# The v projection of a fused four-layer kernel: two full float32 products per pair of sequences, or three products of high and low parts

## The chip, the cores and the metric

The kernel runs on one core of one Trainium2 chip, as one launch. The metric is the device time in microseconds (us) of that core. A profiled execution has a span, from its first to its last instruction, that is a little shorter than its device time.

## The reference

64 sequences of 64 tokens with 256 features pass through four layers: a choice of three small networks per sequence, an adapter with one of 16 experts per sequence, an attention block with a feed-forward network, and a mixture of eight experts. The change lies in the attention block, in the third line of this cut:

```python
x = _ln(src) * (1.0 + scale) + shift
q, k = (x @ Wq + bq), (x @ Wk + bk)        # both in heads of 16
v = (x @ Wv + bv).reshape(B, S, 16, 16).transpose(0, 2, 1, 3)
scores = einsum('bhqd,bhkd->bhqk', q / 4, k) + attention_bias
probs = softmax(where(src_mask, -inf, scores))
ctx = einsum('bhqk,bhkd->bhqd', probs, v)
```

All inputs and weights are float32.

## The kernel before

The first layer runs first, on 18 tiles of four sequences (the functions `r_...`; some 25 to 250 us of the span); the first ten of its rounds are written out one by one, and set-up work for the later layers is put between them by the tables `setup` of each engine. Then come eight groups of eight sequences (512 tokens), in a software pipeline of four streams: A (adapter, and q, k and v), B (attention), D (feed-forward) and C (routing). The table `ORDER` (lines 58 to 61) gives the order of the steps within a round; every engine goes through it with its own functions. A round works on stream A of group i, B of group i-1, D of group i-2 and C of group i-3. Rounds 0 to 3 are written out, rounds 4 to 7 are a loop. From some 1010 us on, 71 tiles go through the experts.

Stream A ends with `A.q`, `A.k`, `A.v0` and `A.v1`. The scaled input stands as `xmT` (features on partitions, two halves of 128, 512 tokens), and VectorE has split it into `thigh` (rounded to the type float32r) and `tlow` (what is left, also float32r). For q and k the weights are split as well, in `whigh` and `wlow`, and `in_parts` makes six matmuls of each product: high by high, high by low, low by high, each for two halves of 128 features. A matmul of float32 by float32 takes two records in the trace (a weight load and a stream each); one of float32r by float32r takes one.

v is done by `a_v` (line 718). Here tokens are the stationary operand and the weight is the moving one: a unit v0 to v3 is one PSUM bank with two pairs of sequences. For seven of the eight pairs the two sequences are neighbours, and line 727 multiplies 128 tokens at once: two matmuls in float32, `xmT` by `wv`, 256 columns. The eighth pair is sequences 7 and 0, and line 731 makes four matmuls of 64 tokens for it. ScalarE copies each unit out of its bank into `vbd` (its `a_v`); TensorE's next round begins with `A.x1`, whose two units take the banks of v2 and v3. `ua.wait_free` waits until a bank's last unit was read.

The weights q and k are split during the first layer: ScalarE's `high` (line 1257) copies them into `whigh` after round 6 (`setup_qk`), VectorE subtracts after round 7 (line 1872). `w_split` counts finished splits.

Of the kernel before, what the change touches and what calls it, by code (L numbers as in the profile page):

```python
# [23 lines left out]
F32R = mybir.dt.float32r  # L24
# [8 lines left out]
B, S, D = 64, 64, 256  # L33
P = 128
DC = D // P
GB = 8
# [4 lines left out]
FF = 1024  # L41
FC = FF // P
# [147 lines left out]
def build(nc, t):  # L190

    ctx = ExitStack()
    with ctx:
        def sb(name, shape, dt=F32, of=ctx):
            return of.enter_context(nc.sbuf_tensor(name, shape, dt))
# [3 lines left out]
        def sem(name):  # L199
            if name not in sems:  # L200
                sems[name] = ctx.enter_context(nc.semaphore(name))
            return sems[name]
# [93 lines left out]
        gsb = lambda name, shape, dt=F32: sb(name, shape, dt, groups)  # L296
# [29 lines left out]
        w2raw0 = cut(0, 2560, [10, D], r_raw)  # L326
        early = gsb("early", [P, NE * FC * D])

        whigh, wlow = (gsb(n, [P, 12 * D], F32R) for n in ("whigh", "wlow"))
        both = lambda a, n: [w[:, a * D:a * D + 2 * n].rearrange("p (k n) -> p k n", k=2) for w in (whigh, wlow)]  # L330
        wq, wk, wf1 = both(0, D), both(2, D), both(4, FF)
        downT = gsb("downT", [P, DC, A1])
        upT = gsb("upT", [A1, D])
        expT = gsb("expT", [A1, ND + 1, A1])
# [2 lines left out]
        wv, wo = (wat[:, k * 512:(k + 1) * 512].rearrange("p (k n) -> p k n", k=2) for k in range(2))  # L337
# [3 lines left out]
        thigh, tlow = (gsb(n, [P, DC, GT], F32R) for n in ("thigh", "tlow"))  # L341
        xmT = gsb("xmT", [P, DC, GT])
# [37 lines left out]
        w2low, w2high = (sb(n, [P, NE * FC, D], F32R) for n in ("w2low", "w2high"))  # L380
        w2all = w2raw[:, :].rearrange("p (e n) -> p e n", n=D)
        w1slot = [sb(f"w1slot{k}", [P, DC, FF]) for k in range(2)]
        b2rows = sb("b2rows", [P, NE, D])
        hid = sb("hid", [P, 2, FC, P])
        hid_h, hid_l = (sb(n, [P, 2, FC, P], F32R) for n in ("hid_h", "hid_l"))
        xs = sb("xs", [P, 2, DX])
        xsT = sb("xsT", [P, 2, D])
        ys = sb("ys", [P, 2, D])
# [4 lines left out]
        raw_qk = [xres[:, 2 * k:2 * k + 2, :] for k in range(2)]  # L393
# [242 lines left out]
        def _(pe):  # L636
            mm = nc.tensor.matmul

            def dense(u, i, name, pairs, rows=P, cols=slice(0, GT)):

                u.wait_free(pe, i, name)
                o = u.bank(name)[0:rows, cols]
                for k, (a, b) in enumerate(pairs):
                    last = mm(o, a, b, start=(k == 0), stop=(k == len(pairs) - 1))  # L644
                u.fill(last)

            def in_parts(w, x, c):


                return [(a[:, k, ck(c)], b[:, k, :]) for a, b in ((w[0], x[0]), (w[0], x[1]), (w[1], x[0]))  # L650
                        for k in range(2)]
# [54 lines left out]
            def a_q(i):  # L706
                if ready0(i):
                    pe.wait_ge(sem("l2_loaded"), 16 * len(W_L2))
                    pe.wait_ge(sem("w_split"), 6)
                pe.wait_ge(sem("xm_ready"), i + 1)  # L710
                for c in range(2):
                    dense(ua, i, f"q{c}", in_parts(wq, (thigh, tlow), c))
# [5 lines left out]
            def a_v(i, units):  # L718


                for n in units:
                    ua.wait_free(pe, i, f"v{n}")
                    for h, b in enumerate(v_seqs(n)):
                        o = ua.bank(f"v{n}")[:, h * D:(h + 1) * D]
                        for k in range(2):
                            if b + 1 < GB:
                                last = mm(o, xmT[:, k, b * S:(b + 2) * S], wv[:, k, :], start=(k == 0), stop=(k == 1))  # L727
                        if b + 1 == GB:
                            for j, bj in enumerate((b, 0)):
                                for k in range(2):  # L730
                                    last = mm(o[j * S:(j + 1) * S, :], xmT[:, k, bj * S:(bj + 1) * S], wv[:, k, :],
                                              start=(k == 0), stop=(k == 1))
                    ua.fill(last)
# [72 lines left out]

            def d_f1(i, chunks):
                if ready0(i):
                    pe.wait_ge(sem("w_split"), 7)
                pe.wait_ge(sem("h3_split"), i + 1)  # L810
                for f in chunks:
                    dense(ua, i + 2, f"f{f}", in_parts(wf1, (dhigh, dlow), f))
# [30 lines left out]
            def c_rk(i):  # L843
# [3 lines left out]
                for n in range(TT + 1):  # L847
# [3 lines left out]
                    if n < TT:  # L851
                        last = mm(o, upper[:, :], picked[:, n, :], start=(n == 0), stop=True)
                ub.fill(last)

            steps = {"A.x1": a_x1, "A.dn": a_dn, "A.ex": a_ex, "A.up": a_up, "A.r1": a_r1, "A.x2": a_x2, "A.q": a_q,
                     "A.k": a_k, "A.v0": lambda i: a_v(i, (0, 1)), "A.v1": lambda i: a_v(i, (2, 3)),
                     "B.s0": lambda i: b_s(i, 0), "B.s1": lambda i: b_s(i, 1), "B.p0": lambda i: b_p(i, 0),
                     "B.p1": lambda i: b_p(i, 1), "B.t0": lambda i: b_t(i, 0), "B.t1": lambda i: b_t(i, 1),
                     "B.o": b_o, "B.r2": b_r2, "D.h3": d_h3,
                     **{f"D.f1{n}": (lambda i, k=k: d_f1(i, (2 * k, 2 * k + 1))) for k, n in enumerate("abcd")},  # L860
                     "D.f2a": lambda i: d_f2(i, 0), "D.f2b": lambda i: d_f2(i, 1), "D.r3": d_r3,
                     "C.h4": c_h4, "C.lg": c_lg, "C.hr": c_hr, "C.rk": c_rk}
# [161 lines left out]
            for c in range(DC):  # L1024
                for k in range(2):
                    last = mm(PS[:, c:c + 1], wo[:, k, ck(c)], col("L2_cond_bv", k), start=(k == 0), stop=(k == 1))
# [81 lines left out]
        def _(act):  # L1108
            def acts(out, src, func, **kw):
                return nc.scalar.activation(out, src, func, **kw)  # L1110
# [146 lines left out]
            def high(w, whole):  # L1257
                return acts(w[0], whole, ACT.Copy)
# [12 lines left out]
            def setup_qk():  # L1271
                act.wait_ge(sem("l2_loaded"), 16 * len(W_L2))
                high(wq, raw_qk[0]).then_inc(sem("w_high"), 1)
                high(wk, raw_qk[1]).then_inc(sem("w_high"), 1)

            def setup_f1():
                act.wait_ge(sem("wf1_loaded"), 16)
                high(wf1, raw(0, FF)).then_inc(sem("w_high"), 1)
# [47 lines left out]
            def r_round(t_, k):  # L1326
# [7 lines left out]
                r_mid(t_, k)  # L1334

            setup = {3: setup_ada, 6: setup_qk, 7: setup_f1, 9: setup_sty}
            setup_w()
            act.wait_ge(sem("tcls_ready"), 1)
# [63 lines left out]
        def _(v):  # L1402
# [464 lines left out]
                    r_down(t_ - 1, 1 - k)  # L1867

            def setup_qk():
                for n, (w, whole) in enumerate(((wq, raw_qk[0]), (wk, raw_qk[1]))):  # L1870
                    v.wait_ge(sem("w_high"), n + 5)
                    tt(w[1], whole, w[0].bitcast(F32), ALU.subtract).then_inc(sem("w_split"), 1)

            def setup_f1():
                v.wait_ge(sem("w_high"), 7)
                tt(wf1[1], raw(0, FF), wf1[0].bitcast(F32), ALU.subtract).then_inc(sem("w_split"), 1)

            setup = {0: (setup_l1,), 1: (lambda: setup_ex(0),), 2: (lambda: setup_ex(1), setup_angles),
                     3: (setup_bsel, setup_emb), 4: (setup_ada,), 5: (lambda: setup_sty(0),),
                     6: (lambda: setup_sty(1),), 7: (lambda: setup_sty(2), setup_qk),  # L1880
                     8: (lambda: setup_sty(3), setup_f1), 9: (lambda: setup_sty(4),)}
            setup_slots()
            setup_w1()
# [61 lines left out]
            e, start, idle, src = (plan[k] for k in ("e", "start", "idle", "src"))  # L1945
# [274 lines left out]
```

## Time and profile before

| | |
|---|---|
| device time, three runs | 1514.39, 1514.42, 1519.97 us |
| profiled execution: device time | 1514.43 us |
| profiled execution: span | 1512.6 us |
| mean granted TensorE clock | 0.913 of 2.4 GHz |
| TensorE busy | 1244.1 us (82%) |
| VectorE / ScalarE / GpSimd busy | 853.0 / 626.3 / 551.4 us |

The engines' names in the rows: PE is TensorE's stream of matmuls, PEld its weight loads, DVE is VectorE, ACT ScalarE, POOL GpSimd. A record of a matmul lasts from its begin to its modelled end, and the next one begins before that; what a matmul costs in a row of them is the distance from start to start. ScalarE's activations stand under the helper's line 1110 and are told apart by their tiles.

### The profile page before, as it was taken

How to read it: one execution, taken by the hardware profiler on the slowest of the kernel's cores; microseconds unless marked ns; L12 is line 12 of the kernel's file. 1: busy time of each engine (PE TensorE's matmuls, PEld its weight loads, DVE VectorE, ACT ScalarE, POOL GpSimd, SP SyncE). 2: the span in 40 equal slices, each digit the busy share in tenths (PEclk: the TensorE clock that was granted, in tenths of full speed). 3: DMA queues.
4: the chain of work that ended last, by engine and by line, in shares of the span. 5: the costliest groups of instructions: out<-in, count | busy, mean ns of one | idle time of the engine just before them, and what ended most of it. 6: DMA issues, size and time to landing. Idle time of an engine off the chain costs nothing.

```text
span 1512.6 us, 33342 instructions
## 1 busy us (share of the span) xinstructions
PE 1244.1 (82%) x9974; PEld 1047.6 (69%) x9975; DVE 853.0 (56%) x2148; ACT 626.3 (41%) x1338; POOL 551.4 (36%) x638
## 2 busy tenths in 40 slices
PE   3698783476989998989898888139999999999993
PEld 3687783254666665657575655129999999999993
DVE  6677773344558576675848462655454454454451
ACT  3355541143646473727373633513333333333331
POOL 4577781222314251524243412622233233233231
PEclk9899996588999999999899998559999999999997
DMA  7311114011303030302121015146666666666664
GB/s 175 90 43 48 40 46 101 4 44 27 71 1 85 19 95 9 92 12 83 28 70 42 29 63 203 70 123 203 207 196 187 206 196 187 206 199 185 206 199 131
DMA packets 152217, 159.57 MB, mean 105 GB/s; under 512 B 81248, under 2 KB 130904, under 8 KB 151960
## 3 DMA queue, kind: packets, MB, share of 16 engines
q1 hardware_dynamic: 133160, 133.09, 28.9%
q0 software_dynamic: 13616, 17.78, 5.7%
q10 hardware_dynamic: 5376, 7.87, 1.8%
q8 instruction: 36, 0.59, 0.2%
q14 instruction: 29, 0.24, 0.1%
HBM read 130.97 MB, written 31.92 MB: 108 GB/s over the span
## 4 chain that ended last, share of the span: by engine, by line
PE 62%; DVE 11%; POOL 4%; issue 4%; ACT 3%; DMA 1%; SPq 1%; POOLq 0%; DVEq 0%; ACTq 0%
PE banks_b L1075 13%; PE banks_a L644 11%; PE banks_a L1062 9%; PE banks_b L1062 8%; PE banks_a L820 5%; PE banks_a L727 3%; PE banks_b L644 2%; PE banks_b L765 2%; PE banks_b L836 2%; PE banks_b L752 1%; DVE more L1559 1%; ACT early L1110 1%; POOL rows_in L2083 1%; PE banks_a L1050 1%; PE banks_b L744 1%
## 5 line engine op out<-in xcount | busy, mean ns | idle before, releaser
L1075 PE MATMUL banks_b<-w2high,hid_h 128*128 x568 | 166.5, 293 | 0.0
L1075 PE MATMUL banks_b<-w2high,hid_l 128*128 x568 | 160.5, 283 | 0.0
L1075 PE MATMUL banks_b<-w2low,hid_h 128*128 x568 | 160.4, 282 | 0.0
L1110 ACT ACTIVATE hid<-banks_a,b1c 128x128 f32<-128x128 f32 x288 | 82.4, 369 | 183.7 <-PE banks_a L1062 183.7
L1110 ACT ACTIVATE hid<-banks_b,b1c 128x128 f32<-128x128 f32 x280 | 80.1, 368 | 150.2 <-PE banks_b L1062 150.2
L1062 PE MATMUL banks_a<-xsT,w1slot 128*128 128x128 f32 x1152 | 136.0, 277 | 3.3 <-DMA w1slot<-L_cond_exp_w 3.3
L2182 POOL DMA_INDIRECT sums<-ys,idxc x71 | 117.1, 1649 | 56.0 <-POOL idxc L2179 51.3
L1062 PEld LDWEIGHTS banks_a<-xsT,w1slot 128*128 128x128 f32 x1152 | 133.3, 194 | 3.6 <-issue 3.6
L1062 PE MATMUL banks_b<-xsT,w1slot 128*128 128x128 f32 x1120 | 130.8, 275 | 0.0
L1062 PEld LDWEIGHTS banks_b<-xsT,w1slot 128*128 128x128 f32 x1120 | 128.2, 192 | 0.0
L820 PE MATMUL banks_a<-late,wff 128*128 128x512 f32 x256 | 123.9, 641 | 1.5 <-ACT early L1110 1.5
L2179 POOL CAST idxc<-sc 128x1 uint32 (+1 forms) x71 | 13.3, 188 | 271.6 <-DMA sums<-ys,idxc 251.8
L1075 PEld LDWEIGHTS banks_b<-w2low,hid_h 128*128 128x128 f32 x568 | 108.6, 191 | 0.0
L1075 PEld LDWEIGHTS banks_b<-w2high,hid_l 128*128 128x128 f32 x568 | 108.5, 191 | 0.0
L1075 PEld LDWEIGHTS banks_b<-w2high,hid_h 128*128 128x128 f32 x568 | 108.3, 191 | 0.0
L2070 POOL TENSOR_TENSOR sc<-sc,smx 128x1024 f32<-128x1024 f32 x32 | 60.2, 1901 | 131.8 <-DVE smx L1494 131.8
L1971 DVE COPY xsT<-banks_a 128x256 f32<-128x256 f32 x71 | 30.2, 426 | 137.8 <-PE banks_a L1050 137.8
L820 PEld LDWEIGHTS banks_a<-late,wff 128*128 128x128 f32 x256 | 51.7, 207 | 63.0 <-issue 60.4
L1985 DVE TENSOR_TENSOR hid_l<-hid,hid_h 128x512 fp32r<-128x512 f32 x142 | 91.3, 684 | 0.0
L2083 POOL DMA_INDIRECT rows_in<-hrow,idx x64 | 67.4, 1053 | 40.6 <-issue 21.5
L1995 DVE TENSOR_TENSOR ys<-banks_b,b2rows 128x256 f32<-128x256 f32 x71 | 30.2, 425 | 82.9 <-issue 43.5
L1110 ACT ACTIVATE late<-banks_a,colv 128x512 f32<-128x512 f32 x80 | 54.2, 707 | 53.0 <-PE banks_a L644 51.4
(378 smaller groups left out, 2991.0 us busy)
## 6 DMA issues: line engine op xcount, KB each, us to landing
w1slot<-L_cond_exp_w SPq DMA_DIRECT2D x71, 1024.0 KB, 4.9
early<-fside_Bx16xSxS SPq DMA_DIRECT2D x64, 256.0 KB, 4.0
xs<-rows_in SPq DMA_DIRECT2D x71, 129.0 KB, 4.5
w2raw<-L_cond_exp_w SPq DMA_DIRECT2D x8, 1024.0 KB, 12.3
r_ins<-x SPq DMA_DIRECT2D x72, 64.0 KB, 2.1
early<-x1n SPq DMA_DIRECT2D x8, 512.0 KB, 3.9
sums<-xres SPq DMA_DIRECT2D x8, 512.0 KB, 4.4
x1n<-xmT ACTq DMA_DIRECT2D x36, 64.0 KB, 2.0
```

Source lines behind the costliest of these rows:

```text
L644: last = mm(o, a, b, start=(k == 0), stop=(k == len(pairs) - 1))
L727: last = mm(o, xmT[:, k, b * S:(b + 2) * S], wv[:, k, :], start=(k == 0), stop=(k == 1))
L765: last = nc.tensor.transpose(ub.bank(f"pt{duo}{k}")[:, m * P:(m + 1) * P], sc[:, n // 8, 2 * (n % 8):2 * (n % 8) + 2, :].rearrange("p a b ...
L820: last = mm(ua.bank(f"g{c}"), wf2[:, k, ck(c)], fT[:, k, :], start=(k == 0), stop=(k == FC - 1))
L836: last = mm(ub.bank("lg")[:, n * NE:(n + 1) * NE], hfT[:, k, n * P:(n + 1) * P], wrt[:, k, :], start=(k == 0), stop=(k == 1))
L1062: last = mm(bank8(2 + 2 * k + h)[:, ck(f % 4)], w1slot[k][:, c, ck(f)], xsT[:, k, ck(c)], start=(c == 0), stop=(c == 1))
L1075: last = mm(bank8(6 + k)[:, 0:D], h[:, k, f, :], w[:, bass.ds(e * FC + f, 1), :].rearrange("p a n -> p (a n)"), start=(f + n == 0), stop=( ...
L1110: return nc.scalar.activation(out, src, func, **kw)
L1985: tt(hid_l[:, k, at, :], hid[:, k, at, :], hid_h[:, k, at, :].bitcast(F32), ALU.subtract)\
L2070: g.tensor_tensor(sc[:, pr, :, :], sc[:, pr, :, :], wide, ALU.subtract)\
L2083: g.indirect_dma_start(out=rows_in, out_offset=bass.IndirectOffsetOnAxis(ap=idx[:, n, k:k + 1], axis=0), in_=hrow[:, n, k, :], in_offset=N ...
L2182: g.indirect_dma_start(out=sums, out_offset=bass.IndirectOffsetOnAxis(ap=idxc[:, k:k + 1], axis=0), in_=ys[:, k, :], in_offset=None, compu ...
```

## The change

`a_v` computes the seven neighbouring pairs from the parts that stand there already for q and k: `thigh` by the weight's high part, `thigh` by its low part, `tlow` by its high part, each for two halves of the features, six matmuls of 256 columns in float32r. The pair of sequences 7 and 0 stays as it was, with `xmT` and `wv` in float32. The weight's parts `wvs` take 512 more columns in `whigh` and in `wlow`; ScalarE and VectorE make them right behind those of q and k, with one more activation and one more subtraction. The counts that wait for splits go up by one. Two buffers of the expert stage change places in memory.

```diff
-        whigh, wlow = (gsb(n, [P, 12 * D], F32R) for n in ("whigh", "wlow"))
+        whigh, wlow = (gsb(n, [P, 14 * D], F32R) for n in ("whigh", "wlow"))
...
-        wq, wk, wf1 = both(0, D), both(2, D), both(4, FF)
+        wq, wk, wf1, wvs = both(0, D), both(2, D), both(4, FF), both(12, D)
...
+        hid = sb("hid", [P, 2, FC, P])
+        hid_h = sb("hid_h", [P, 2, FC, P], F32R)
         b2rows = sb("b2rows", [P, NE, D])
-        hid = sb("hid", [P, 2, FC, P])
-        hid_h, hid_l = (sb(n, [P, 2, FC, P], F32R) for n in ("hid_h", "hid_l"))
+        hid_l = sb("hid_l", [P, 2, FC, P], F32R)
...
-                    pe.wait_ge(sem("w_split"), 6)
+                    pe.wait_ge(sem("w_split"), 7)
...
+                parts = [(x[:, k, :], w[:, k, :]) for x, w in ((thigh, wvs[0]), (thigh, wvs[1]), (tlow, wvs[0])) for k in range(2)]
                 for n in units:
...
-                        for k in range(2):
-                            if b + 1 < GB:
-                                last = mm(o, xmT[:, k, b * S:(b + 2) * S], wv[:, k, :], start=(k == 0), stop=(k == 1))
-                        if b + 1 == GB:
+                        if b + 1 < GB:
+                            for k, (x, w) in enumerate(parts):
+                                last = mm(o, x[:, b * S:(b + 2) * S], w, start=(k == 0), stop=(k == len(parts) - 1))
+                        else:
...
+                high(wvs, wv).then_inc(sem("w_high"), 1)
...
-                for n, (w, whole) in enumerate(((wq, raw_qk[0]), (wk, raw_qk[1]))):
+                for n, (w, whole) in enumerate(((wq, raw_qk[0]), (wk, raw_qk[1]), (wvs, wv))):
```

The waits of `d_f1` and of VectorE's `setup_f1` go from 7 to 8 in the same way.

On TensorE, at the end of stream A in a round of the loop, before: behind the last matmuls of k (line 644) come 14 matmuls of line 727 for the seven pairs, in the table's order of units, and four of line 731 for the pair of 7 and 0.

```order
L644 MATMUL banks_a<-thigh,wlow 128x512 x2
L144 REGISTER_ALU
L727 MATMUL banks_a<-wat,xmT 128x256 x4
...
L727 MATMUL banks_a<-wat,xmT 128x256 x2
L731 MATMUL banks_a<-wat,xmT 64x256 x4
L1037 REGISTER_ALU
L1037 COMPARE_AND_BRANCH
```

And now, the same place (line 645 is the old 644, 729 the old 727, 733 the old 731); the first unit and the last are shown.

```order
L645 MATMUL banks_a<-thigh,wlow 128x512 x2
L144 REGISTER_ALU
L729 MATMUL banks_a<-whigh,thigh 128x256 x2
L729 MATMUL banks_a<-wlow,thigh 128x256 x2
L729 MATMUL banks_a<-whigh,tlow 128x256 x2
...
L144 REGISTER_ALU
L729 MATMUL banks_a<-whigh,thigh 128x256 x2
L729 MATMUL banks_a<-wlow,thigh 128x256 x2
L729 MATMUL banks_a<-whigh,tlow 128x256 x2
L733 MATMUL banks_a<-wat,xmT 64x256 x4
```

Each pair has become three rows of two matmuls, 42 in a round in place of 14; nothing else on TensorE has another place.

On VectorE, behind the splits of q's and k's weights after round 7 of the first layer, now:

```order
L1875 TENSOR_TENSOR wlow<-xres,whigh 128x512 x2
L1875 TENSOR_TENSOR wlow<-wat,whigh 128x512
```

Before, the first of these rows stood there alone (as line 1872). ScalarE has one more activation, `whigh` from `wat`, behind its two after round 6.

## Rows read from the trace of the kernel before

**Rows 1.** The page: busy time of each engine; the ending chain by line.

```profile
PE 1244.1 (82%) x9974; PEld 1047.6 (69%) x9975; DVE 853.0 (56%) x2148; ACT 626.3 (41%) x1338; POOL 551.4 (36%) x638
...
PE banks_b L1075 13%; PE banks_a L644 11%; PE banks_a L1062 9%; PE banks_b L1062 8%; PE banks_a L820 5%; PE banks_a L727 3%; PE banks_b L644 2%; PE banks_b L765 2%; PE banks_b L836 2%; PE banks_b L752 1%; DVE more L1559 1%; ACT early L1110 1%; POOL rows_in L2083 1%; PE banks_a L1050 1%; PE banks_b L744 1%
```

**Rows 2.** The chain in order of time: start us, us, what.

```profile
303.66 6.04 PE banks_a L727 x28
...
779.77 1.11 PE banks_a L690 x16
...
841.47 6.04 PE banks_a L727 x28
```

**Rows 3.** Line 727's records: duration ns min/median/max, first and last start us.

```profile
L727 PE MATMUL banks_a<-wat,xmT x224: 377/379/379, 303.5 to 847.1; 128*128 128x256 f32 x112
```

**Rows 4.** Timeline of PE, last v: start us, us, what, count, [idle before <-releaser].

```profile
841.31 6.20 PE L727 MATMUL banks_a<-wat,xmT 128*128 128x256 f32 x28
847.44 1.09 PE L731 MATMUL banks_a<-wat,xmT 128*64 128x256 f32 x8
...
849.47 0.66 PE L669 MATMUL banks_a<-ident,more 128*128 128x128 f32 x4 [0.35 <-ACT early L1110]
```

**Rows 5.** Timeline of PE: float32r by 256 columns, first layer and expert stage.

```profile
100.10 0.28 PE L992 MATMUL banks_b<-w2hi,thigh 128*128 x1
...
101.42 0.28 PE L992 MATMUL banks_b<-w2hi,tlow 128*128 x1
...
1203.30 0.28 PE L1075 MATMUL banks_b<-w2low,hid_h 128*128 x1
...
1206.05 3.74 PE L1062 MATMUL banks_b<-xsT,w1slot 128*128 128x128 f32 x32
```

**Rows 6.** Weight loads by line: count, busy us, mean ns, idle before.

```profile
L992 PEld LDWEIGHTS banks_b<-w2hi,thigh 128*128 128x128 f32 x72 | 14.4, 200 | 4.2 <-issue 4.2
```

**Rows 7.** Timeline of ACT while v is computed, same round as rows 4.

```profile
841.17 2.81 ACT L1110 ACTIVATE early<-banks_a,bkh,head_half 128x512 f32<-128x512 f32 x4
843.82 0.79 ACT L1110 ACTIVATE early<-banks_a 64x256 f32<-64x256 f32 x2
...
846.68 0.77 ACT L1110 ACTIVATE early<-banks_a 64x256 f32<-64x256 f32 x2 [0.96 <-PE banks_a L727]
848.59 0.83 ACT L1110 ACTIVATE early<-banks_a 64x256 f32<-64x256 f32 x3 [1.14 <-PE banks_a L731]
```

**Rows 8.** Timelines of DVE and POOL as a round begins.

```profile
692.12 0.69 DVE L1527 TENSOR_TENSOR dlow<-late,dhigh 128x512 fp32r<-128x512 f32 x1 [13.47 <-ACT dhigh L1110]
...
768.32 1.46 POOL L2053 COPY wsel<-expT 64x64 f32 x8
```

**Rows 9.** Timelines of ACT, DVE, POOL, PE: the set-up's splits and what follows.

```profile
111.73 1.15 ACT L1110 ACTIVATE whigh<-xres 128x512 fp32r<-128x512 f32 x2
113.67 0.84 ACT L1110 ACTIVATE r_ins<-banks_a,b1t 128x256 f32<-128x256 f32 x2 [0.79 <-issue]
...
123.38 1.28 DVE L1872 TENSOR_TENSOR wlow<-xres,whigh 128x512 fp32r<-128x512 f32 x2
...
125.44 0.76 DVE L1819 CAST r_high<-r_ins 128x512 fp32r<-128x512 f32 x2
...
125.94 2.82 POOL L2114 TENSOR_TENSOR r_high<-r_ins,r_high 128x512 fp32r<-128x512 f32 x2 [1.30 <-DVE r_high L1819]
...
127.47 0.38 PE L978 MATMUL banks_a<-w2hi,r_high 128*128 x1 [2.23 <-POOL r_high L2114]
```

**Rows 10.** Stretches: length, busy us by engine, PEclk, DMA; rounds, then two pieces.

```profile
601.90:680.90 79.00, 72.11 (x571) 49.37 (x570) 54.27 (x144) 42.44 (x70) 29.42 (x30) 0.96 0.20 53
680.90:761.30 80.40, 73.50 (x572) 50.55 (x571) 54.28 (x144) 42.50 (x70) 30.64 (x32) 0.94 0.20 54
...
751.60:755.00 3.40, 2.31 (x25) 2.10 (x26) 3.40 (x9) 0.60 (x2) 0.00 (x0) 0.93 0.00 0
755.00:758.40 3.40, 3.40 (x10) 2.67 (x10) 1.90 (x15) 0.69 (x1) 1.23 (x3) 0.57 0.00 0
```

More of the change, by code:

```diff
@@ L808, in d_f1 @@
                 if ready0(i):
-                    pe.wait_ge(sem("w_split"), 7)
+                    pe.wait_ge(sem("w_split"), 8)
                 pe.wait_ge(sem("h3_split"), i + 1)
@@ L1874, in setup_f1 @@
             def setup_f1():
-                v.wait_ge(sem("w_high"), 7)
+                v.wait_ge(sem("w_high"), 8)
                 tt(wf1[1], raw(0, FF), wf1[0].bitcast(F32), ALU.subtract).then_inc(sem("w_split"), 1)
```

## The prediction, made before the changed kernel was run

> **What bounds the kernel now.** I read the page first: TensorE is busy for 82% of the span, the others for 36 to 56%, and the chain that ended last runs mostly over TensorE's lines; line 727, the matmuls that the change replaces, has 3% of it by itself [rows 1]. Then the chain in order of time: each of the eight groups has a piece of 28 records of line 727, the first at 303.66 and the last at 841.47 us, of 6.04 us [rows 2]. So v is on the path in every group, and all of it. Eight times 28 is 224, and these 224 records last 377 to 379 ns, without one that is slower [rows 3]: TensorE had its higher clock, 2.4 GHz, in every v. A change of v's matmuls is therefore sized from one group and taken eight times, if what follows moves up with it.
>
> **What is removed and added on TensorE.** In the last group 28 records (14 float32 matmuls, two records each) start at 841.31, and line 731 follows at 847.44 [rows 4]: 6.13 us, or 0.219 us a record. The new matmuls are of a form that the trace shows elsewhere: 128x128 stationary, float32r, 256 columns moving. In the first layer twelve of them stand in a row, the first at 100.10 and the twelfth at 101.42, 0.120 us from start to start; in the expert stage 23 stand between 1203.30 and 1206.05, 0.1196 us each [rows 5]. Both were at the higher clock, as v is. Seven pairs by six makes 42 records, 42 x 0.1196 = 5.02 us. A group's v gets shorter by 6.13 - 5.02 = 1.11 us, and eight groups by 8.9 us. Line 731's four matmuls stay. Why so little: a float32 matmul costs two records of 0.219 us, 0.44 us, and three float32r matmuls stand in its place, 0.36 us; less than a fifth goes.
>
> How far can 0.1196 be off? No row of this form is dearer in a long row; 0.146 (6.13 / 42) is where the gain is gone. Downwards there is little room. The nearest shorter thing is line 1062, with the same loads and 128 columns: 32 records in 3.74 us, the last of them with some 0.28 us of its own as its neighbours have, so 31 distances of 0.1116 us [rows 5]. As the low end that makes 42 x 0.1116 = 4.69 us, and 11.5 us in all. The rows of the same form decide; I keep 1.11 us.
>
> The Trainium skill has another price in TensorE: Matmul & The Clock Gate, section Back-to-back issue gap: 262 cycles for 256 columns of an isolated stream, 0.109 us. By that estimate v would take 4.6 us and the sum below would be near 1502.7; no row here reaches it with a weight load for every 256 columns, so the measured 0.1196 is used.
>
> **Does what follows move up?** Three engines could stand in the way. ScalarE copies the units out. In the last group it is with k until v0's copy starts at 843.82, and before v2 and v3 it waits for TensorE, 0.96 and 1.14 us [rows 7]. With units of 12 x 0.1196 = 1.44 us in place of 1.75, v1 is filled some 3.0 us after v's start, at 844.3, while ScalarE ends v0 near 844.6; so v1 is read up to 0.3 us after its fill, and v2 and v3 are waited for as before, since a copy pair (0.77 to 0.83 us) is shorter than a unit. The 0.35 us that the second unit of `A.x1` waits for v3's copy [rows 4] stays as it is: the copy comes after v3's fill, wherever that is. VectorE's first work in a round waited 13.47 us for ScalarE's `dhigh`, which itself comes behind v's copies, so VectorE moves up too [rows 8]. GpSimd scatters rows while v runs and then copies `wsel` at 768.32, done by 769.8 [rows 8]; TensorE needs that at 779.77 (line 690) [rows 2]: 10 us of room. The loads of x and of the bias are asked for a round ahead. I count the whole 8.9 us.
>
> **The set-up.** ScalarE's two splits took 1.15 us, so a third costs 0.57 us; behind them ScalarE idled 0.79 us before its next activation [rows 9], and that hides it. VectorE's two took 1.28 us, a third costs 0.64, put at 0.6 us. This one is not hidden: VectorE goes on without a pause to the casts of `r_high` at 125.44, on which GpSimd waited 1.30 us, and on GpSimd TensorE waited 2.23 us at 127.47 [rows 9]. So the first layer ends later by 0.6 us; the bounds are 0 (if a later round's waits take it up) and 1.2 us (both splits in full). The wait for the seventh split is met at about 125 us, and v of the first group begins at 303.66 [rows 2]: nothing. The moved buffers and counts issue nothing.
>
> **The sum**, against the profiled execution: 1514.43 - 8.9 + 0.6 = 1506.1 us. That execution's time is the median of the three runs (1514.42), so the prediction holds for the median as it stands. It is 0.55% less, a little beyond 0.5% (7.6 us, to 1506.85), which is about the least that a measurement of this kernel can tell from no change.
>
> **The rivals.**
>
> *The clock gives or takes a piece.* Two neighbouring rounds with the same work differ by 1.4 us, 79.0 and 80.4 us, with a granted clock of 0.96 and 0.94; the longer one has a stretch at half clock (0.57 in 755.0 to 758.4) right after one in which TensorE was busy for only 2.31 of 3.40 us, and the shorter one has none there [rows 10]. All waits of the two rounds are alike, so this depends on where in time they fall. The change moves each round by 1.1 us more than the one before, so such stretches come and go. One is worth 1.4 us, and of the eight groups some will gain one and some will lose one; two net either way is 2.8 us. That makes 1503 to 1509 around the forecast, and with three or four net taken 1510 to 1512, or given 1500 to 1502. Nothing in the rows says which sign.
>
> *The gain is taken up by another engine.* If ScalarE's copies or a chain that began before v set the next round's begin, a part of 8.9 us stays unseen: with half of it 1510.6, with none 1515.0. Against it stand the waits in rows 7 and 8. It would need one of them to be a false reading.
>
> *Slower: the weight loads come out from under the streams.* The change turns 28 loads into 42, each of 128 rows by 128 columns, and halves what each stream hides. A load of this form lasts 0.200 us [rows 6]. If loads followed one another without overlap, v would go by them: 42 x 0.200 = 8.4 us, 2.27 us more than now, and the kernel would take 1514.43 + 18.2 + 0.6 = 1533.2 us. It decides from 0.146 us a record on. Against it: the same loads stand before records that start every 0.1196 us [rows 5], in hundreds of matmuls. The Trainium skill, TensorE: Matmul & The Clock Gate, section The mechanism, speaks for this rival: a load overlaps with a matmul in flight only where its row group differs, and all of these take all rows. The trace doesn't agree, as 0.1196 between starts is less than the load's 0.200.
>
> *It doesn't do what it says.* That the seven pairs stayed in float32, or were done in four products, would show in the order of instructions, which has 42 float32r matmuls in each round; I give this nothing.
>
> **How the numbers follow.** The forecast, all of v's gain with the clock's pieces about even (1503.5 to 1508.5): 0.60. The clock takes more (to 1512): 0.17. The clock gives more (to 1500), or the record is nearer to 0.1116: 0.12. Taken up by half or more: 0.08. Slower by exposed loads: 0.02. What is left, 0.01, I give to a slower first layer. For the range I go from 1501.5 to 1511.5: it leaves out the taken-up case beyond half, the exposed loads, and the ends of the clock's cases, together under 0.2. For the signs: below 1506.85 lie seven tenths of the forecast's case (0.42) and all of the clock's gift (0.12), 0.54 for faster; 0.44 for within 0.5%; 0.02 for slower.
>
> **What would show each step.** In the changed kernel's profile line 729 should have 42 records per group, 336 in all, and from its first start to line 733's first start 5.0 us: if it is 6 or more, the price per record was wrong. ScalarE's waits before v2 and v3 should stay near 1 us, and the 0.35 us before the second `A.x1` unit too; if TensorE waits longer there, the copies are the new bound. Rounds from v to v should measure 77.9 or 79.3 us in place of 79.0 and 80.4; a count of half-clock stretches that is off by two or more explains a miss of 3 us. VectorE should have a third split of 0.6 us behind the two at 123 us, and line 978 should begin 0.6 us later there than at 127.47. Wrong would be the whole picture if the rounds keep 79 us while v is shorter by 1.1.

## The result, and the profile after

The changed kernel takes 1503.26 us (median of five runs, 1500.75 to 1504.93) where the kernel before takes 1514.42 (five runs, 1513.68 to 1519.97). The ratio is 0.9922, with an interval of 0.9907 to 0.9937: 11.2 us less where 8.3 were forecast. The profiled execution took 1502.69 us, its span is 1500.8 us, and the granted clock is 0.913 of 2.4 GHz, as before.

First the page, as in [rows 1]: busy time of each engine, and the chain that ended last by line.

```profile
PE 1235.9 (82%) x10086; PEld 1044.8 (70%) x10087; DVE 853.0 (57%) x2149; ACT 627.3 (42%) x1339; POOL 551.6 (37%) x638
...
PE banks_b L1077 13%; PE banks_a L645 11%; PE banks_a L1064 9%; PE banks_b L1064 8%; PE banks_a L822 5%; PE banks_a L729 3%; PE banks_b L645 2%; PE banks_b L767 2%; PE banks_b L754 1%; PE banks_b L838 1%; DVE more L1562 1%; ACT early L1112 1%; POOL rows_in L2086 1%; PE banks_a L1052 1%; DVE sc L1491 1%
```

TensorE has 112 records more (10086 for 9974: 14 in each of eight groups) and is busy 8.2 us less. Next line 729 by itself (duration in ns, first and last start in us) and the last v in TensorE's timeline, which answer to [rows 3] and [rows 4].

```profile
L729 PE MATMUL banks_a<-whigh,thigh x112: 277/283/283, 305.5 to 837.0; 128*128 128x256 f32 x112
...
832.61 0.40 PE L729 MATMUL banks_a<-whigh,thigh 128*128 128x256 f32 x2
...
837.40 0.40 PE L729 MATMUL banks_a<-whigh,tlow 128*128 128x256 f32 x2
837.73 1.09 PE L733 MATMUL banks_a<-wat,xmT 128*64 128x256 f32 x8
839.75 0.66 PE L670 MATMUL banks_a<-ident,more 128*128 128x128 f32 x4 [0.35 <-ACT early L1112]
```

Three products stand there, 112 records each, 336 in all. From the first start, 832.61, to the last pair of records, 837.40, there are 40 distances in 4.79 us, 0.1198 us each; line 733 starts 0.33 us after that pair, 0.09 more than two distances. v is 837.73 - 832.61 = 5.12 us in place of 6.13, so a group saves 1.01 us.

ScalarE's copies of the same v, as in [rows 7]:

```profile
835.12 1.58 ACT L1112 ACTIVATE early<-banks_a 64x256 f32<-64x256 f32 x4
837.12 0.77 ACT L1112 ACTIVATE early<-banks_a 64x256 f32<-64x256 f32 x2 [0.42 <-PE banks_a L729]
838.88 0.83 ACT L1112 ACTIVATE early<-banks_a 64x256 f32<-64x256 f32 x3 [0.99 <-PE banks_a L733]
```

v0 and v1 are now copied in one go, and ScalarE still waits for TensorE before v2 and v3, 0.42 and 0.99 us. Behind v TensorE waits for the copies as long as before, the 0.35 us above.

Where the 11.8 us of the span went is told by stretches that begin at the same instruction in both kernels. First before, from the first v's start to the second's and so on (the columns are those of [rows 10]), and as a last line from the last line 731 to the first tile of the experts:

```profile
303.50:372.05 68.55, 44.47 (x430) 31.91 (x429) 33.50 (x68) 22.24 (x39) 16.76 (x17) 0.83 0.17 39
372.05:444.33 72.28, 66.02 (x525) 44.31 (x524) 38.41 (x82) 38.86 (x62) 18.64 (x21) 0.98 0.17 38
444.33:522.88 78.55, 72.05 (x571) 49.06 (x570) 54.48 (x144) 42.25 (x69) 22.14 (x19) 0.96 0.17 41
522.88:601.93 79.05, 72.15 (x572) 49.05 (x571) 54.27 (x144) 42.44 (x69) 29.29 (x30) 0.96 0.21 55
...
680.91:761.27 80.36, 73.46 (x571) 50.52 (x570) 54.28 (x144) 42.46 (x69) 30.61 (x32) 0.94 0.20 54
...
847.44:1014.30 166.86, 93.11 (x664) 64.00 (x663) 92.43 (x279) 65.94 (x91) 58.73 (x43) 0.75 0.30 100
```

And after:

```profile
305.51:373.04 67.53, 45.25 (x443) 32.62 (x442) 33.39 (x68) 22.55 (x39) 17.19 (x18) 0.77 0.17 40
373.04:442.79 69.75, 63.45 (x540) 43.01 (x538) 38.41 (x82) 38.53 (x62) 17.64 (x17) 1.00 0.17 39
442.79:518.63 75.84, 69.34 (x586) 47.76 (x584) 54.47 (x144) 42.29 (x69) 22.68 (x22) 0.98 0.18 43
518.63:596.62 77.99, 71.10 (x585) 48.74 (x584) 54.27 (x144) 42.42 (x69) 29.30 (x30) 0.96 0.21 55
596.62:675.61 78.99, 72.44 (x586) 49.55 (x584) 54.27 (x144) 42.43 (x69) 30.30 (x32) 0.94 0.21 55
...
837.73:1002.70 164.97, 91.43 (x664) 62.71 (x663) 92.39 (x279) 66.20 (x91) 59.47 (x44) 0.77 0.30 102
```

The two rounds left out in each list are 78.98 and 80.04 us before, 78.02 and 78.98 after. Now the account:

| piece | before | after | difference | of it v | the rest |
|---|---|---|---|---|---|
| up to the first v | 303.50 | 305.51 | +2.0 | | +2.0 |
| first v to second | 68.55 | 67.53 | -1.0 | -1.0 | 0 |
| second to fourth | 150.83 | 145.59 | -5.2 | -2.0 | -3.2 |
| fourth to eighth | 318.43 | 313.98 | -4.45 | -4.05 | -0.4 |
| last v | 6.13 | 5.12 | -1.0 | -1.0 | 0 |
| behind the last v | 665.2 | 663.1 | -2.1 | | -2.1 |

Eight v bring -8.1 us. Two other places bring -5.3: the two rounds from the second v to the fourth, where the granted clock rose from 0.98 to 1.00 and from 0.96 to 0.98 (0.02 x 72.28 and 0.02 x 78.55, some 3.0 of the 3.2 us by estimate), and the drain behind the last v. In that drain the same 664 records were busy for 93.11 us before and for 91.43 after, at a clock of 0.75 and 0.77: the same work in less time, so it is the clock. Against that, the first v starts 2.0 us later. This is one execution of each kernel; the changed kernel's second profile, below, tells which of these differences come back.

Those 2.0 us lead into the set-up. The third split in VectorE's, GpSimd's and TensorE's timelines of the changed kernel, as in [rows 9]:

```profile
122.33 1.28 DVE L1875 TENSOR_TENSOR wlow<-xres,whigh 128x512 fp32r<-128x512 f32 x2
123.53 0.69 DVE L1875 TENSOR_TENSOR wlow<-wat,whigh 128x512 fp32r<-128x512 f32 x1
124.99 0.76 DVE L1822 CAST r_high<-r_ins 128x512 fp32r<-128x512 f32 x2
...
125.49 2.81 POOL L2117 TENSOR_TENSOR r_high<-r_ins,r_high 128x512 fp32r<-128x512 f32 x2 [1.91 <-DVE r_high L1822]
...
127.02 0.38 PE L980 MATMUL banks_a<-w2hi,r_high 128*128 x1 [2.83 <-POOL r_high L2117]
```

From the first split to the casts it is 2.66 us, before 2.06, and TensorE's wait grew from 2.23 to 2.83: 0.60 us on both engines, as forecast. (The wait ends at 127.02 and not 0.6 us later than 127.47: in this execution all of it, from the first split on, comes 1.05 us earlier.) But then comes what the forecast had no term for. The stretch with that wait and the one behind it, changed kernel:

```profile
125.80:129.30 3.50, 2.28 (x15) 2.29 (x16) 3.47 (x4) 1.19 (x3) 3.50 (x5) 0.87 0.22 60
129.30:132.70 3.40, 3.40 (x22) 3.40 (x21) 0.74 (x2) 0.77 (x2) 3.22 (x4) 0.64 0.26 63
```

and before, the same place:

```profile
125.80:129.30 3.50, 1.83 (x15) 1.83 (x16) 3.47 (x6) 2.24 (x4) 3.36 (x4) 1.00 0.16 47
129.30:133.00 3.70, 3.70 (x31) 3.50 (x31) 2.10 (x5) 0.66 (x2) 3.52 (x6) 1.00 0.33 84
```

Behind the longer wait the clock is 0.64 in this execution, and TensorE gets through 22 records in 3.40 us where it got through 31 in 3.70. It isn't so in every execution with that wait, as the experiments show.

### The profile page after: what moved, and what is told of

It reads as the page before. It is cut to its first block, busy times and chain, and to the rows that moved or that the text cites. A ratio compares the mean times of both kernels' runs of the same rounds, so it can differ in the third digit from the quotient of the medians.

```text
span 1500.8 us, 33568 instructions
## 1 busy us (share of the span) xinstructions
PE 1235.9 (82%) x10086; PEld 1044.8 (70%) x10087; DVE 853.0 (57%) x2149; ACT 627.3 (42%) x1339; POOL 551.6 (37%) x638
## 4 chain that ended last, share of the span: by engine, by line
PE 62%; DVE 11%; POOL 4%; issue 3%; ACT 3%; DMA 1%; SPq 1%; POOLq 0%; DVEq 0%; ACTq 0%
PE banks_b L1077 13%; PE banks_a L645 11%; PE banks_a L1064 9%; PE banks_b L1064 8%; PE banks_a L822 5%; PE banks_a L729 3%; PE banks_b L645 2%; PE banks_b L767 2%; PE banks_b L754 1%; PE banks_b L838 1%; DVE more L1562 1%; ACT early L1112 1%; POOL rows_in L2086 1%; PE banks_a L1052 1%; DVE sc L1491 1%
```

## The experiments

The theory after the result: v gives 1.01 us in each group, the third split takes 0.6 us plus what the clock does behind it, and the remaining 3 us are half-clock stretches (TensorE at 1.2 GHz) that went away by themselves because the work moved. The rivals: that the set-up costs nothing, or gives something; and that a v of three products saves more than its own records show, by a shorter chain behind it.

**The split alone.** The new weights are made, and v is computed in float32 as before.

```diff
-                        if b + 1 < GB:
-                            for k, (x, w) in enumerate(parts):
-                                last = mm(o, x[:, b * S:(b + 2) * S], w, start=(k == 0), stop=(k == len(parts) - 1))
-                        else:
+                        for k in range(2):
+                            if b + 1 < GB:
+                                last = mm(o, xmT[:, k, b * S:(b + 2) * S], wv[:, k, :], start=(k == 0), stop=(k == 1))
+                        if b + 1 == GB:
```

> v is computed as before, in float32; only the weight's third split in the first layer stays, with the counts that wait for it. Theory A (each v is worth about 1.1 us, the split costs 0.6 us on VectorE's way to TensorE, and what is left of the 11 us measured comes from half-clock stretches that fall elsewhere): slower than before by 0.6 us, and by up to 3 us with a half-clock stretch more in the first layer, 1515 to 1517.5; the last round of the first layer begins 0.6 us or more later. Rival B (the shift in memory or the split itself brings the surplus of 3 us): 1511.5 or less. The eight v keep 28 records and 6.1 us each.

Measured: 1515.51 us, beside 1513.57 of the kernel before on the same chip; ratio 1.0006 (0.9993 to 1.0018), which is -1.1 to +2.7 us. The gain is gone with the matmuls, so it comes from them and from what they move; the buffers' new places, which this kernel keeps, bring no gain either. The split's own price isn't settled by this: 0.6 and 2 both lie inside. In this kernel's profile the wait ahead of the first layer's line 980 is 2.83 us as well, but the clock stays at 1.00 behind it, and the first v starts at 301.5 us, 2.0 earlier than in the kernel before.

**Four products, and two.** `tlow` by `wvs[1]` is added (56 records in each v); or `tlow` by `wvs[0]` is taken away (28 records; v then lacks the low part of its input, so this kernel leaves work out).

```diff
-  ((thigh, wvs[0]), (thigh, wvs[1]), (tlow, wvs[0]))
+  ((thigh, wvs[0]), (thigh, wvs[1]), (tlow, wvs[0]), (tlow, wvs[1]))
```

> The changed kernel with low by low as a fourth product: 56 records a group instead of 42. Theory A: 14 x 0.1196 x 8 = 13.4 us more than the changed kernel's 1503.3, so 1516.7, give or take 3 for half-clock stretches; v takes 6.7 us from its first record to line 733's. Rival C (TensorE is not what paces the round there, ScalarE's copies are): less than 7 us more, under 1510. Against the kernel before: slower by 0.1 to 0.2%, within its uncertainty.

> The changed kernel without the product of the input's low part by the weight's high part: v is less exact, that part of the computation is left out. 28 records a group. Theory A: 13.4 us less than 1503.3, 1489.9 give or take 3; but a unit then takes 8 x 0.1196 = 0.96 us and ScalarE's copy pair of 0.77 plus its latency is near it, so TensorE's wait before the second unit of A.x1 may grow from 0.35 us to at most 1. Rival C (copies pace it): 1498 or more.

Measured: four products 1522.55 us, ratio 1.0054 (1.0037 to 1.0071); two products 1485.55, ratio 0.9813 (0.9796 to 0.9829). v takes 6.80 us with four, 5.12 with three, 3.44 with two: 1.68 us for 14 records, 0.120 each, the price of the sum. But eight times 1.68 is 13.4 us, and the medians differ from the changed kernel's by 19.3 and by 17.7 us. Both missed their expectation, on opposite sides. In the profiles, from the first v's start to the last line 733, it is 549.7, 532.2 and 517.2 us with four, three and two: 17.5 and 15.0 apart. What is beyond that lies ahead of the first v and behind the last, which differ between executions of one kernel too. A round of two products, and two rounds of four:

```profile
590.55:665.53 74.98, 67.85 (x571) 45.90 (x570) 54.29 (x144) 42.41 (x69) 30.41 (x31) 0.98 0.22 56
```

```profile
528.27:606.29 78.02, 71.13 (x600) 49.20 (x598) 54.27 (x144) 42.43 (x69) 28.44 (x29) 0.98 0.20 54
606.29:687.33 81.04, 74.15 (x600) 52.05 (x598) 54.26 (x144) 42.42 (x69) 30.61 (x33) 0.94 0.21 54
```

With two products each of the last four rounds is 75.0 us at 0.98; with three they alternate between 78.0 and 79.0 at 0.96 and 0.94; with four they lie between 78.0 and 81.0. The two rounds of four have the same 600 records and differ by 3.0 us. So the rounds' time is v's records plus a loss to the clock, by estimate (one less the granted clock, times the round) 1.5 to 5 us, and the second is no steady function of the first.

**The wait that the clock falls behind, filled.** In every round of the loop TensorE waits before the logits. TensorE's timeline of the changed kernel, and the stretches from that wait on:

```profile
642.37 2.33 PE L838 MATMUL banks_b<-wrt,more 128*128 128x8 f32 x16 [2.74 <-DVE more L1565]
...
638.90:642.30 3.40, 0.73 (x2) 0.00 (x0) 3.30 (x4) 0.00 (x0) 1.47 (x1) 1.00 0.00 1
642.30:645.70 3.40, 3.33 (x18) 2.81 (x19) 3.17 (x13) 0.00 (x0) 1.02 (x1) 0.72 0.00 0
645.70:649.10 3.40, 3.40 (x6) 1.33 (x5) 3.19 (x7) 0.38 (x1) 0.00 (x0) 0.50 0.00 0
```

The wait is there before the change as well, with 2.75 us. In the experiment ten matmuls in float32r of 512 columns are put into it, into a free bank that is written over before anyone reads it. They add work and take nothing away.

```diff
+                if not isinstance(i, int) or i + 3 < NG:
+                    ua.wait_free(pe, i + 3, "g1")
+                    for _ in range(10):
+                        mm(ua.bank("g1"), whigh[:, 0:P], whigh[:, 0:GT], start=True, stop=True)
                 pe.wait_ge(sem("hf_ready"), i + 1)
```

> The changed kernel with ten float32r matmuls of 512 columns (2.3 us) put into TensorE's wait of 2.7 us before the routing's logits, in rounds 3 to 7, into a bank that is free there; nothing reads them. Theory A on the clock (the half-clock stretch of 6.8 us that follows this wait in every round, and costs 3.4 us, comes from the idle time): without idle time it is gone in five rounds, so up to 5 x 3.4 = 17 us less, 1486 to 1492. Rival D (the granted clock there has another cause, or the next wait takes it up): no less than 1500, or 0 to 3 us more.

Measured: 1489.03 us, ratio 0.9837 (0.9820 to 0.9853), 14.2 us less than the changed kernel, which ran on another chip; by the two ratios it is some 13, and in the profiles 13.5 between the first v and the last. The wait in its timeline, and a round from v to v:

```profile
636.00 2.86 PE L837 MATMUL banks_a<-whigh 128*128 128x512 f32 x10
639.32 1.95 PE L842 MATMUL banks_b<-wrt,more 128*128 128x8 f32 x16 [0.47 <-DVE more L1569]
...
593.55:668.64 75.09, 70.12 (x596) 48.82 (x594) 54.05 (x144) 42.43 (x69) 29.47 (x31) 1.00 0.22 56
```

The idle time fell to 0.47 us, the clock is 1.00 in the whole round, and the last four rounds are 75.1 us each, for 78.0 and 79.0. So the two round times of the changed kernel are one time, 75.1, with 2.9 or 3.9 us lost to half clock. The round of 78.0 has one stretch at half clock, behind this wait; the round of 79.0 has a second one near its end, behind the wait of 1.81 us before `B.r2`, and that went too, though `B.r2`'s wait wasn't filled.

**The same filling in the kernel before**, first in that wait alone, then also with seven matmuls in a second wait (before `B.r2`).

> The kernel before with the same ten filling matmuls in the wait before the logits, rounds 3 to 7, as e4_fill_lg has them. With those half-clock stretches gone from both, this pair shows v alone. Theory A: v lasts 6.13 us here and 5.12 us in e4, eight times 1.01 is 8.1, less the split's 0.6, so 7.5 us above e4's 1489.0, 1496.5 give or take 2 for the first layer; v's rounds are 1.0 us longer than e4's 75.1. Rival E (the new v is worth the whole 11 us by itself, the clock has no part): 1500 or more, rounds of 76.5.

> The kernel before with the filling matmuls of e5 and seven more (1.6 us) in TensorE's wait of 1.8 us before the second normalisation's transposes, the other place at which e5's profile shows half-clock stretches. Theory A: the rounds from the fourth on are all 76.2 us, as e5's one round without a stretch is, 1.1 more than e4's 75.1; the time is 1496.5 give or take 1.5, 7.5 above e4. Rival E (the new v is worth more than its records): rounds of 76.5 or more without a stretch, 1500 or more.

Measured: 1499.24 us, ratio 0.9891 (0.9873 to 0.9908), and 1494.87, ratio 0.9877 (0.9851 to 0.9903). With one filling the last four rounds are uneven, 76.15 to 78.4 us. With two they are 76.14 twice and 77.4 twice (at 0.98), where 76.2 was expected of all; one of the shorter reads:

```profile
514.90:591.04 76.14, 72.81 (x589) 50.17 (x588) 54.04 (x144) 42.42 (x69) 29.37 (x30) 1.00 0.21 57
```

This is the cleanest measure of the change: a round with no half clock in it takes 76.14 us before and 75.09 after, 1.05 less, beside the 1.01 that v's own rows show. In these rounds nothing takes the gain up, and nothing adds to it. The first of the two kernels was slower than expected, as its later rounds kept stretches at half clock (78.4 us at 0.96). The second, expected at 1495.0 to 1498.0, came 0.1 us below that, 5.8 us above the filled changed kernel where 7.5 were expected.

**The third split, moved.** ScalarE's and VectorE's work on the weight of v goes behind the first layer's last tile, and the waits for its count go with it.

```diff
-                high(wvs, wv).then_inc(sem("w_high"), 1)
-                for n, (w, whole) in enumerate(((wq, raw_qk[0]), (wk, raw_qk[1]), (wvs, wv))):
+                for n, (w, whole) in enumerate(((wq, raw_qk[0]), (wk, raw_qk[1]))):
...
+            high(wvs, wv).then_inc(sem("w_high"), 1)
...
             setup_mask()
+            v.wait_ge(sem("w_high"), 8)
+            tt(wvs[1], wv, wvs[0].bitcast(F32), ALU.subtract).then_inc(sem("w_split"), 1)
```

> The changed kernel with the weight's third split moved from the first layer to the wait for the first rows of the groups, where ScalarE and VectorE idle some ten microseconds. Theory A: the first layer is 0.6 us shorter, and up to 2.5 us more if the half-clock stretches of the first layer that the changed kernel's profile shows behind the split go with it: 1500 to 1502.7, and not above the changed kernel. Rival F (the later split delays the first v): 1504 or more, first v no earlier than 305.5.

The changed kernel was run once more beside it:

> The changed kernel itself, beside the others on the same chip: 1500.5 to 1505.5, ratio to before 0.992 to 0.995; v 5.12 us in all eight groups, half-clock stretches not all where the first profile has them.

Measured: 1499.29 us with the split moved, ratio 0.9896 (0.9880 to 0.9913), beside 1503.57 unmoved, ratio 0.9922 (0.9905 to 0.9939): 4.3 us apart, more than was expected, though the intervals overlap. The place in the first layer, TensorE's timeline and the stretches there, with the split moved:

```profile
126.67 0.38 PE L982 MATMUL banks_a<-w2hi,r_high 128*128 x1 [2.23 <-POOL r_high L2121]
...
126.80:130.20 3.40, 3.40 (x29) 3.40 (x30) 2.88 (x4) 0.92 (x3) 3.30 (x5) 1.00 0.30 80
130.20:133.60 3.40, 3.40 (x29) 3.20 (x28) 2.18 (x8) 0.52 (x2) 2.73 (x4) 1.00 0.16 41
```

The wait is 2.23 us again and the clock stays at 1.00. But it stays there in the changed kernel's second profile too, behind the long wait:

```profile
127.69 0.38 PE L980 MATMUL banks_a<-w2hi,r_high 128*128 x1 [2.83 <-POOL r_high L2117]
...
126.47:129.97 3.50, 2.28 (x19) 2.29 (x20) 3.47 (x4) 1.18 (x3) 3.50 (x5) 1.00 0.21 56
129.97:133.37 3.40, 3.40 (x29) 3.20 (x28) 1.76 (x4) 0.77 (x2) 3.22 (x4) 1.00 0.26 63
```

Of the eight profiled executions with the split in the first layer, all with a wait of 2.82 to 2.84 us, four have the half clock behind it, and their first v starts at 305.3 to 305.5 us. In the other four it starts at 301.5 to 305.0, 302.9 on average; in the five without that split at 300.9 to 303.5, 302.2 on average. So the split costs some 0.7 us by itself, as near to the 0.6 of the sum as such a spread allows, and some 2.5 more in the executions in which the clock falls behind it. Nor do the 4.3 us between the two kernels show that price: in their profiles (2.5 us of span apart) the first v differs by 0.7 us and the drain by 1.9, and neither has half clock at that wait.

The second profile also tells which differences of the account come back. From the second v to the fourth:

```profile
370.80:440.50 69.70, 63.39 (x539) 43.02 (x538) 38.43 (x82) 38.52 (x62) 17.60 (x17) 1.00 0.17 39
440.50:516.37 75.87, 69.36 (x586) 47.78 (x585) 54.48 (x144) 42.28 (x69) 22.76 (x22) 0.98 0.18 43
```

That is 145.6 us again, as with the split moved, with the first v at 303.4 and 302.7; with v in float32 it was 150.8 and, in the split-only kernel, 150.4. The later rounds are 78.0 and 79.0 in turn in all three executions. So the 3.2 us of these rounds go with the new v and not with the time at which the loop begins. The other two pieces don't come back: the first v starts at 303.4 us, beside 303.5 before the change, and the drain takes 664.4 us, beside 665.2.

**Both together**: the split moved and the wait filled.

> Both together: the late split and the filling matmuls of e4. Theory A: the gains add, 1489.0 less 0.6 to 3 us, 1486 to 1488.4. Rival D (what the filling gave is taken back when the rounds fall elsewhere in time): 1490 or more.

Measured: 1486.41 us (1483.96 to 1489.51), ratio 0.9814 (0.9797 to 0.9831): 28 us less than the kernel before on the same chip, 17 less than the changed kernel, and inside the expectation. Its last four rounds are 75.1 us at 1.00.

**The filling with two and with four products**, one execution each.

> e3 (low by high left out of v) with the filling matmuls of e4. Theory A: 14 records less are 1.68 us, and with no stretch in either the rounds are 75.1 - 1.7 = 73.4 us; the step of 18 us from e8 to e3 shrinks to 13.4 from e4, near 1475.6. Rival C (copies pace v): rounds of 74.5 or more.

> e2 (four products) with the filling matmuls of e4. Theory A: rounds without a stretch are 75.1 + 1.7 = 76.8 us; rounds with one differ from that by half its length. Rival C: 75.5 or less.

Measured: 1485.54 and 1512.27 us. Both miss: a round of each reads

```profile
590.24:665.22 74.98, 70.12 (x581) 47.76 (x580) 54.29 (x144) 42.41 (x69) 30.44 (x30) 0.98 0.22 56
```

```profile
603.58:682.60 79.02, 74.71 (x610) 52.31 (x609) 54.27 (x144) 42.44 (x69) 30.32 (x32) 0.96 0.21 55
```

With two products the filling changes nothing, 74.98 us with it and without, and the clock is 0.98 in both; with four, stretches stay in every round. The filling doesn't remove the loss whatever the kernel: with three products it does. With two products a stretch at half clock, some 3.4 us long, stands a little behind the logits whether the wait ahead of them is 2.75 us or, filled, 0.48: there it isn't that wait that brings it. I expected stretch-free rounds of 73.4 and 76.8 us. If the lost clock, (1 - 0.98) x 74.98 = 1.5 and (1 - 0.96) x 79.02 = 3.2 us, is taken off, 73.5 and 75.8 are left: near the expected time with two products, 1.0 us short of it with four. This is an estimate, and too rough to show a record's price.

## Why the prediction was right

The median, 1503.26, lies in the range, 2.8 us below the predicted time. It is just outside the case that got 0.60 (1503.5 to 1508.5) and inside the rival in which the clock gives more, which got 0.12, and that rival is what the runs show. The mechanism of v is right; how near the time came is partly luck, since a gain of v that was put 0.8 us too high hid part of what the clock gave. Step by step:

- **TensorE bounds, and all of v is on the path.** Right. The change of v's records is seen in the rounds, 1.05 us with the clock level, and v alone was 1.01.
- **0.1196 us a record.** Right: 0.1198. The sum left out the 0.09 us between the last record and line 733; with it the gain is 8.1 us and not 8.9. The Trainium skill, TensorE: Matmul & The Clock Gate, section Back-to-back issue gap, has 262 cycles for 256 columns, 0.109 us; the trace doesn't agree, with a weight load for each. That the sum by it, 1502.7, is near the measured time is luck, as v took 5.12 us and not 4.6.
- **The rival of exposed loads.** It gave 8.4 us for 42 records; v took 5.12. The Trainium skill's rule in the same page, The mechanism, by which these loads overlap with nothing, isn't borne out here either.
- **ScalarE's copies.** Right that they don't bound. v1 is read without a wait, as forecast; the wait before v2 is 0.42 us, not near 1. The 0.35 us before the second unit of `A.x1` stayed. With two products TensorE waits for the copies in both units, 0.39 and 0.19 us, so copies do become late there; with three they have room.
- **The gain taken up.** Didn't happen. The forecast rounds of 77.9 and 79.3 us came as 78.0 and 79.0.
- **The third split, 0.6 us.** 0.60 at its place, on VectorE and TensorE alike, and some 0.7 at the first v where the clock doesn't fall. What the step missed is that the wait can have a second price: behind 2.82 to 2.84 us the clock fell in four executions of eight, behind 2.22 to 2.23 in none of five. The sign that line 978 begins 0.6 us later than at 127.47 was put too simply, as the start of all this moves by more than that between executions.
- **The clock's pieces even.** This is the term that was mis-sized. It was put at zero; in the profiled pair it was -3.2 us from the second v to the fourth, -2.1 in the drain, -0.4 in the later rounds and some +1.4 in the first layer (2.0 less 0.6). These make -4.3 us, and the sum then comes to 1514.4 - 8.1 + 0.6 - 4.3 = 1502.6, beside 1502.7 in the profiled execution. Only the pieces in the rounds come back in the second profile; with these alone the sum is 1514.4 - 8.1 + 0.6 - 3.6 = 1503.3, beside the median's 1503.26. The forecast rightly said that a count of stretches off by two or more would explain a miss of 3 us. It was wrong that this depends on where in time the rounds fall: with v in float32 (before, and split only) and with three products alike, the four rounds up to the last v came back within 0.1 us in executions whose first v began some 2 us apart.

What stays open: why a stretch falls where it does. The filled kernels show that the loss is gone in rounds of three products when the wait before the logits is filled. They don't show why the same filling changes nothing with two products, nor why three products settle into 78.0 and 79.0 in turn. That the 3.2 us from the second v to the fourth go with the new v was seen in three executions against two, not tried by itself. The drain's 2.1 us and the first v's 2.0 were seen in one pair of executions.

## What to carry to other kernels

Price a change of matmuls from start-to-start distances of the same form in the same trace: that gave v to 0.1 us. On an engine whose clock moves, compare rounds at the same granted clock before crediting a change with its whole difference, since here a round's loss to the clock (2.9 to 3.9 us) was about three times the change's own effect or more. And where TensorE waits some 2 to 3 us in a loop and the clock is half behind it, try matmuls that nothing reads in that wait: they cost nothing on the path here and with three products brought more than the change itself, with two nothing, so only a run shows whether they help.

## What the runs showed of the hardware that I had not expected

Idle time on the bounding engine could be paid twice: as itself, and as half clock behind it. Adding 50 matmuls that nobody reads took 13 to 14 us off the kernel. In the loop the loss also isn't random from one execution to the next: the rounds of 78.0 and 79.0 us returned in three executions (the changed kernel, its second run, the one with the split moved) whose first v began at 305.5, 303.4 and 302.7. By such patterns the rounds of two, three and four products, in steps of 13.4 us of records, came out 15.0 and 17.5 us apart. In the first layer it does vary: behind the same wait of 2.8 us the clock fell in half of the executions, two of one and the same kernel among them, one with and one without.
